# An iteration of 75 ticks in place of 83, in a software pipeline over images

### What is the reference?

```python
# layer 0: inverted residual
h = relu(bn(einsum('oc,bchw->bohw', w1, x)))          # 96 -> 576 channels
h = relu(bn(dwconv3x3(h, wdw)))                       # 3x3 by channel
x = x + bn(einsum('oc,bchw->bohw', w2, h))            # 576 -> 96
# layer 1
ca = channel attention from abs(rfft2(x)); sa = spatial attention from mean, l2, resized spectrum
y = x * ca * sa
aux = concatenate([y, coord, resize(abs(rfft2(y)).mean(1))], 1)     # 101 channels
offset = _conv(aux, off_w, off_b, (1, 1))             # 18 channels: 9 taps x (dx, dy)
gate = sigmoid(_conv(relu(_conv(aux, dg1_w, dg1_b, (1, 1))), dg2_w, dg2_b))
y_base = _conv(y, base_w, base_b, (1, 1))
sampled = _grid_sample_taps(y, px, py)                # bilinear, 9 taps per pixel
y_def = einsum('bcthw,oct->bohw', sampled, def_w.reshape(c, c, 9)) + def_b[None, :, None, None]
z = (1 - gate) * y_base + gate * y_def
out = relu(batchnorm(z) + x)                          # mean and variance over all images and pixels
```

### Which lines change?

The iteration has as many ticks as there are sampling parts. What sampling still has to do after its last part (transposes, products, mixing, turning back, statistics) is done in the first ticks of the next iteration, for the image `last`. Attention starts eight ticks earlier: its ticks 0 to 7 are the last eight ticks of the iteration before. Expansion starts at tick 60 in place of 73, and its second half is planned from age 34 in place of 37. One more iteration drains the pipeline.

```diff
-TICKS = N_TH + LAG_TURN
+TICKS = N_TH
-START = 73
-MIDDLE = 31
+AHEAD = 8
+START = 60
+MIDDLE = 28
+def attending(tick, at, old):
+    return (at, tick + AHEAD) if tick + AHEAD < TICKS else (old, tick + AHEAD - TICKS)
+
+def sampling(tick, lag, sa, last):
+    return (sa, tick - lag) if tick >= lag else (last, tick - lag + N_TH)
...
-    other = [1.8 if LAG_DVE <= t < N_TH + LAG_DVE else 0.2 for t in range(TICKS + DVE_LAG)]
+    other = [1.8] * TICKS
     for t, name, _ in ATTEND:
-        other[t + DVE_LAG] += {...}.get(name, 0)
+        other[(t - AHEAD + DVE_LAG) % TICKS] += {...}.get(name, 0)
...
-                iteration(*(Img(None, k) if 0 <= k < N else None for k in (i + 2, i + 1, i, i - 1)))
+                iteration(*(Img(None, k) if 0 <= k < N else None for k in (i + 2, i + 1, i, i - 1, i - 2)))
...
-            for i in range(N - 3, N + 1):
+            for i in range(N - 3, N + 2):
                 single(i)
...
# TensorE, and the other engines in the same manner
-            def iteration(new, old, at, sa):
+            def iteration(new, old, at, sa, last):
                 for tick in range(TICKS):
-                    if sa is not None:
-                        if 0 <= tick - LAG_PE < N_TH:
-                            turn_samples(sa, tick - LAG_PE)
-                        t, rest = divmod(tick - LAG_TAPS, 3)
-                        if rest == 0 and 0 <= t < NT:
-                            taps(sa, t)
-                        ...
+                    im, n = sampling(tick, LAG_PE, sa, last)
+                    if im is not None:
+                        turn_samples(im, n)
+                    im, n = sampling(tick, LAG_TAPS, sa, last)
+                    if im is not None and n % 3 == 0:
+                        taps(im, n // 3)
+                    ...
                     ex, age = expanding(tick, new, old)
                     ...
-                    if at is not None:
+                    im, age = attending(tick, at, old)
+                    if im is not None:
                         for st, name, j in ATTEND:
-                            if st == tick:
-                                attend(at, name, j)
+                            if st == age:
+                                attend(im, name, j)
```

More of the change, by code:

```diff
@@ L180, in expand_schedule @@
 def expand_schedule():
-    other = [1.8 if LAG_DVE <= t < N_TH + LAG_DVE else 0.2 for t in range(TICKS + DVE_LAG)]
+    other = [1.8] * TICKS
     for t, name, _ in ATTEND:
-        other[t + DVE_LAG] += {"rows_and_weights": 2.5, "corners": 0.4, "scale": 1.5, "cols0": 0.25, "cols1": 0.25, "pooled": 3.0}.get(name, 0)
+        other[(t - AHEAD + DVE_LAG) % TICKS] += {"rows_and_weights": 2.5, "corners": 0.4, "scale": 1.5, "cols0": 0.25, "cols1": 0.25, "pooled": 3.0}.get(name, 0)
     weight = [1.0] * (PART0[KT] * TAPS1)
@@ L442, in run @@
                 for p in range(2):
-                    iteration(Img(m, 3 + p), Img(m, 2 + p), Img(m, 1 + p), Img(m, p))
-            for i in range(N - 3, N + 1):
+                    iteration(Img(m, 3 + p), Img(m, 2 + p), Img(m, 1 + p), Img(m, p), Img(m, p - 1))
+            for i in range(N - 3, N + 2):
                 single(i)
@@ L459, in _ @@
             sp.dma_start(xb[:, 1, :], d["x"][1]).then_inc(s_x, 16)
-            def iteration(new, old, at, sa):
+            def iteration(new, old, at, sa, last):
                 for tick in range(TICKS):
-                    t, rest = divmod(tick - LAG_TURN - 1, 3)
-                    if sa is not None and rest == 0 and 0 <= t < NT and (t % 4 == 3 or t == NT - 1):
+                    im, n = sampling(tick, LAG_TURN + 1, sa, last)
+                    t, rest = divmod(n, 3)
+                    if im is not None and rest == 0 and (t % 4 == 3 or t == NT - 1):
@@ L466, in iteration @@
                         q = t // 4
                         w = min(ZCH, FLAT - q * ZCH)
-                        wait(sp, s_zev, sa.at(NT, t + 1))
-                        k = sa.slot(NZ, q, 2)
+                        wait(sp, s_zev, im.at(NT, t + 1))
+                        k = im.slot(NZ, q, 2)
                         sp.sem_inc(s_sturn, 1)
-                        sp.dma_start(z_d[sa.at(1)][:, q * ZCH:q * ZCH + w], zc[:, k, 0:w]).then_inc(s_zst[k], 16)
-                    if at is not None:
+                        sp.dma_start(z_d[im.at(1)][:, q * ZCH:q * ZCH + w], zc[:, k, 0:w]).then_inc(s_zst[k], 16)
@@ L473, in iteration @@
+                    im, age = attending(tick, at, old)
+                    if im is not None:
                         for st, name, j in ATTEND:
-                            if st != tick:
+                            if st != age:
                                 continue
                             if name == "scale" and j == 6 and new is not None:
-                                wait(sp, s_y, at.at(7, 7))
+                                wait(sp, s_y, im.at(7, 7))
                                 sp.sem_inc(s_sturn, 1)
-                                wait(sp, s_x1st, at.at(16, 16))
+                                wait(sp, s_x1st, im.at(16, 16))
@@ L481, in iteration @@
                                 sp.sem_inc(s_sturn, 1)
-                                sp.dma_start(xb[:, at.par, :], d["x"][new.at(1)]).then_inc(s_x, 16)
+                                sp.dma_start(xb[:, im.par, :], d["x"][new.at(1)]).then_inc(s_x, 16)
                             if name == "resize1":
-                                wait(sp, s_fev, at.at(N_F, F_USE["resize1", 0] + 1))
+                                wait(sp, s_fev, im.at(N_F, F_USE["resize1", 0] + 1))
                                 sp.dma_start(freq_d[:, :], fqmap[:, :]).then_inc(s_fqd, 16)
-                                wait(sp, s_fqd, at.at(16, 16))
+                                wait(sp, s_fqd, im.at(16, 16))
@@ L491, in iteration @@
                                 g = j // CT
-                                k = at.slot(NG, g, YR)
+                                k = im.slot(NG, g, YR)
                                 nt = j + 1 - CT * g
-                                wait(sp, s_dif, at.at(2 * NG, 2 * g + 2))
+                                wait(sp, s_dif, im.at(2 * NG, 2 * g + 2))
                                 if g == 0:
                                     sp.sem_inc(s_sturn, 1)
-                                    wait(sp, s_mul, at.at(N_TH, -N_TH))
+                                    wait(sp, s_mul, im.at(N_TH, -N_TH))
                                 row = CT * P * g
-                                sp.dma_start(corner_d[at.par][row:row + nt * P, :].rearrange("(t p) c -> p t c", p=P),
+                                sp.dma_start(corner_d[im.par][row:row + nt * P, :].rearrange("(t p) c -> p t c", p=P),
                                              cort[:, k, 0:nt, :, :].rearrange("p t a c -> p t (a c)")).then_inc(s_cor[k], 16)
@@ L778, in turn_z, with iteration @@
                 pe.transpose(y_bank[0:C, P:2 * P], zt[:, sa.slot(NT, t, 2), :], ident[:, :]).then_inc(s_ztr, 1)
-            def iteration(new, old, at, sa):
+            def iteration(new, old, at, sa, last):
                 for tick in range(TICKS):
-                    if sa is not None:
-                        if 0 <= tick - LAG_PE < N_TH:
-                            turn_samples(sa, tick - LAG_PE)
-                        t, rest = divmod(tick - LAG_TAPS, 3)
-                        if rest == 0 and 0 <= t < NT:
-                            taps(sa, t)
-                        t, rest = divmod(tick - LAG_TURN, 3)
-                        if rest == 0 and 0 <= t < NT:
-                            turn_z(sa, t)
+                    im, n = sampling(tick, LAG_PE, sa, last)
[4 more added lines that the diff above has]
+                        taps(im, n // 3)
+                    im, n = sampling(tick, LAG_TURN, sa, last)
+                    if im is not None and n % 3 == 0:
+                        turn_z(im, n // 3)
                     ex, age = expanding(tick, new, old)
@@ L996, in evacuate_z, with iteration @@
                 act.activation(zc[:, k, a * P:(a + 1) * P], y_bank[0:C, P:2 * P], ACT.Copy).then_inc(s_zev, 1)
-            def iteration(new, old, at, sa):
+            def iteration(new, old, at, sa, last):
                 for tick in range(TICKS):
[L1000 to L1005, removed]
+                    im, n = sampling(tick, LAG_PE, sa, last)
+                    if im is not None:
+                        samples(im, n)
+                    im, n = sampling(tick, LAG_TURN, sa, last)
+                    if im is not None and n % 3 == 0:
+                        evacuate_z(im, n // 3)
                     ex, age = expanding(tick, new, old)
@@ L1273, in iteration @@
                     for axis in range(2):
-                        if sa is not None and 0 <= tick - LAG_DVE < N_TH:
-                            lerp(sa, tick - LAG_DVE, axis)
+                        im, n = sampling(tick, LAG_DVE, sa, last)
```

(13 more changed lines are left out.)

### Where does the old version spend its time?

How to read it: one execution, slowest core, us unless ns; L and a number is a source line. 1 busy time by engine, 2 the same in 40 slices (tenths; PEclk the granted TensorE clock), 3 DMA queues, 4 the chain that set the end, 5 groups by cost and what they waited for, 6 DMA issues and landing times.

```text
span 13253.2 us, 225759 instructions
## 1 busy us (share of the span) xinstructions
PE 11160.4 (84%) x72518; PEld 9166.9 (69%) x72518; DVE 10476.7 (79%) x23249; ACT 5229.4 (39%) x10057; POOL 7956.7 (60%) x7204
## 2 busy tenths in 40 slices
PE   4899888889888898988888898898888889889840
PEld 1677677777767777776777777677777767777730
DVE  6688888888888888888888888888888878887542
ACT  2434443434444343444444344434434443443212
POOL 0166666667666666666666666666666666667750
PEclk7788777878778777877878787777888777788755
DMA  0154444445444444444444444444454444444569
GB/s 19 41 154 135 137 136 121 143 137 153 132 137 136 127 142 140 143 140 136 134 132 141 144 142 135 138 128 134 140 151 141 135 138 129 136 138 149 161 182 288
DMA packets 625532, 1830.83 MB, mean 138 GB/s; under 512 B 134439, under 2 KB 244527, under 8 KB 608950
## 3 DMA queue, kind: packets, MB, share of 16 engines
q0 software_dynamic: 460800, 1416.04, 36.6%
q1 hardware_dynamic: 163516, 399.67, 9.6%
HBM read 1534.82 MB, written 280.37 MB: 137 GB/s over the span
## 4 chain that ended last, share of the span: by engine, by line
PE 56%; DVE 20%; issue 9%; ACT 6%; DMA 6%; POOL 3%; SPq 0%; DVEq 0%; ACTq 0%; POOLq 0%
PE bank L753 13%; PE bank L773 9%; DVE sums L1106 8%; PE bank L599 6%; PE bank L588 5%; PE bank L765 4%; DVE gbuf L1238 4%; PE bank L689 3%; PE bank L629 3%; POOL gbuf L555 3%; PE bank L663 3%; DMA xb<-x_scratch 2%; DMA corner_scratch<-cort 2%; PE bank L648 2%; DMA gbuf<-corner_scratch,rowi 2%
## 5 line engine op out<-in xcount | busy, mean ns | idle before, releaser
L555 POOL DMA_INDIRECT gbuf<-corner_scratch,rowi x7200 | 7956.5, 1105 | 4876.8 <-PE bank L765 2307.0
L1238 DVE SCALAR_TENSOR_TENSOR gbuf<-gbuf,wts 128x192 f32<-128x192 f32 (+1 forms) x14400 | 4417.7, 361 | 493.3 <-DMA gbuf<-corner_scratch,rowi 459.5
L1106 DVE SCALAR_TENSOR_TENSOR sums<-hbuf,wdw,sums 128x784 f32<-128x784 f32 x3072 | 3174.0, 1033 | 66.2 <-issue 34.4
L753 PE MATMUL bank<-wc,aux 102*128 102x164 f32 x14400 | 2188.5, 308 | 11.5 <-DMA aux<-freq_scratch 11.5
L753 PEld LDWEIGHTS bank<-wc,aux 102*128 102x128 f32 x14400 | 2105.0, 195 | 100.1 <-DMA aux<-freq_scratch 15.9
L773 PE MATMUL bank<-wd,samp 97*128 97x96 f32 x14400 | 2135.8, 314 | 19.9 <-ACT zc L996 19.8
L773 PEld LDWEIGHTS bank<-wd,samp 97*128 97x128 f32 x14400 | 2083.0, 231 | 39.8 <-ACT samp L985 32.5
L985 ACT ACTIVATE samp<-bank 96x384 f32<-96x384 f32 x2400 | 1162.5, 484 | 1894.1 <-PE bank L765 1881.9
L588 PE MATMUL bank<-xb,w1t 96*128 96x392 f32 (+1 forms) x2240 | 1399.1, 717 | 433.4 <-ACT hbuf L836 403.2
L765 PE MATMUL bank<-ident,gbuf 128*96 128x128 f32 x7200 | 1422.2, 313 | 168.8 <-ACT samp L985 106.2
L836 ACT ACTIVATE hbuf<-bank,scb 128x392 f32<-128x392 f32 (+1 forms) x1024 | 706.8, 690 | 1464.7 <-PE bank L588 994.0
(11 more groups left out here) (155 smaller groups left out, 12037.1 us busy)
## 6 DMA issues: line engine op xcount, KB each, us to landing
corner_scratch<-cort SPq DMA_DIRECT2D x416, 384.0 KB
gbuf<-corner_scratch,rowi POOLq DMA_INDIRECT x7200
gbuf<-z_scratch SPq DMA_DIRECT2D x32, 1200.0 KB, 12.9
xb<-in_x SPq DMA_DIRECT2D x32, 1176.0 KB
x_scratch<-xb SPq DMA_DIRECT2D x32, 1176.0 KB, 6.3
xb<-x_scratch SPq DMA_DIRECT2D x32, 1176.0 KB, 16.8
out<-dwo SPq DMA_DIRECT2D x32, 1176.0 KB, 8.4
z_scratch<-zc SPq DMA_DIRECT2D x192, 192.0 KB, 3.1
```

Source lines behind the costliest of these rows:

```text
L555: pool.indirect_dma_start(out=gbuf[:, k, 4 * a:4 * a + 4, :].rearrange("p a c -> p (a c)"), out_offset=None, in_=corner_d[sa.par], in_offs ...
L753: mm = pe.matmul(bank[:, a * CO:(a + 1) * CO], aux[:, q:q + P], wc[:, tap, :], start=(tap == 0), stop=(tap == TAPS - 1))
L1106: dve.scalar_tensor_tensor(out=ends if tap == TAPS1 - 1 else acc, in0=hb[:, top:top + QUART, dx:dx + W], scalar=wdw[:, k, tap + 1:tap + 2] ...
L1238: ins = dve.scalar_tensor_tensor(out=to, in0=step, scalar=wts[:, sa.par, t, THIRD * th + a, axis:axis + 1], in1=to, op0=ALU.mult, op1=ALU.add)
```

### How fast was the old version?

| | |
|---|---|
| time, median of 3 runs | 13227.06 us (13216.12 to 13255.0) |
| the profiled execution, its own time | 13255.07 us |
| its span | 13253.2 us |
| TensorE busy (matmul) | 11160.4 us, 84% of the span |
| VectorE busy | 10476.7 us, 79% |
| GpSimd busy | 7956.7 us, 60% |
| ScalarE busy | 5229.4 us, 39% |
| mean granted TensorE clock | 0.783 |
| the chain that ended last, by engine | PE 56%, DVE 20%, issue 9%, ACT 6%, DMA 6%, POOL 3% |

### What did the forecast say?

Neither engine was taken as full; the limit moves between VectorE and TensorE. Of 40 us removed, 24 come back, so 16 us an iteration, about 500 us over 32 iterations, are saved: 12740 us, range 12540 to 13060 us.

### What happened to the run time?

The edit cost 1.8% of the run time.

The changed kernel takes 13466.49 us (median, 13453.47 to 13497.01), the kernel before 13228.99 us beside it; the ratio is 1.018 with a 95% interval of 1.0156 to 1.0204. It is slower. Every ratio further down is to the kernel before as measured beside that run, whose median varied a little (13228.99 to 13250.39 us).

The account below looks back on a forecast made before the run.

Parts of the forecast that it names:

- some 24 us of work come back, and 40 - 24 = 16 us are saved in an iteration: Whole iteration: the removed 40 us return about 24 us as longer VectorE-bound stretches, saving 16 us, to 366 us.
- The stretch of 40 us: Behind the last interpolation: VectorE limits with 36.3 of 40 us, GpSimd stands still 38.65 us; it goes as a stretch.
- 382 us with 314 us of VectorE's work: One iteration before the change, from 6044 us on: VectorE works 314 us, TensorE 336 us, neither full.
- VectorE's forecast share of 86%: In the forecast iteration of 366 us VectorE would be 86% busy, against 82% before and 94% from 6280 to 6380 us.
- VectorE's idle time at the small attention steps and at the last convolution tiles is filled in part: Two stretches with 24.6 and 14.2 us of idle VectorE, filled only in part, by the first half's steps beside index work.
- ScalarE holds up transposes, because the index work ends only two ticks before its scratch is overwritten: Border to the next image's row transforms: a stall taking back 16 us and 3 more an iteration, about 13320 us; slower 0.08.
- filling and draining change by a few ticks at most: Start and end of the pipeline: their length was to change by a few ticks at most.

### Why was the prediction wrong?

**The main cause.** The changed kernel is 1.8% slower because the work of the removed ticks brought two new waits with it. (Below, an "age" is a tick of the attention, counted from its start.) The ticks without interpolation were not free time: VectorE worked 36.7 of their 43.1 us, and 31.9 us of that went to the other ticks. First, ScalarE's wait until VectorE has left an expansion buffer moved from ticks with no sampling part close behind it to the first transforms (ages 0 to 7), among sampling parts: with the expanded channels evacuated in place, so that ScalarE waits for no buffer, the changed kernel took 13230.18 us, 0.9988 of the kernel before, and an iteration 8.0 us less, 7.9 of them at that place; the same edit in the kernel before gave 0.9989, nothing. Second, the projections of the expansion's second half moved between the last convolution tiles (ages 62 to 69), where TensorE works 45.2 of 49.8 us and VectorE has hardly a depthwise step: with the expansion's start moved from tick 60 to 65 and its half from 28 to 23, these eight ticks took 35.5 in place of 50.0 us and the kernel 13182.03 us (0.9935). With both edits it took 12937.71 us, 0.979 of the kernel before. So the shorter iteration with these two waits is 1.8% slower than the kernel before, and without them 2.1% faster, in a kernel that leaves out the expanded values.

**The step that failed: some 24 us of work come back, and 40 - 24 = 16 us are saved in an iteration.** VectorE's work stays the same, so 16 us saved had to be 16 us less of its idle time. The stretch of 40 us that the prediction took for the removed ticks held 3.7 us of it by its own rows (36.3 us were work); some 12 us elsewhere had to be filled, and the prediction took that for granted. Measured, 38.2 us were removed, of which 6.3 us were idle, and 45.2 us came back: 31.5 us of VectorE's work in the other stretches, and 13.7 us more of idle time in them.

That the 40 us predicted and the 38.2 us measured agree is luck in part. The prediction took the stretch from GpSimd's standstill (6044 to 6084 us). VectorE's ticks without interpolation lie earlier: it began to interpolate again at 6069.84 us, and the 40 us hold 24 instructions of that, which do not go:

```profile
L1238 DVE SCALAR_TENSOR_TENSOR gbuf<-gbuf,wts 128x192 f32<-128x192 f32 (+1 forms) x24 | 7.3, 360 | 0.0
```

The iteration was also taken a little short: 382 us with 314 us of VectorE's work, where full ones in the middle of the run have 388.3 and 322.2 us. VectorE's forecast share of 86% is near the 85% (321.8 of 377.1 us) that the kernel with both edits reached.

**The prediction: VectorE's idle time at the small attention steps and at the last convolution tiles is filled in part.** At the first (ages 21 to 27) it was, from 24.0 to 18.4 us; at the last tiles it grew, from 9.5 to 28.2 us. The prediction noted that the depthwise steps now end before the last tiles; it did not count that the projections, 15 us of TensorE in ages 62 to 65, come in at the same ticks. Before, those ages had none: the projections stood at ages 67 to 71, behind the tiles. The trace of the kernel before had a sign of this: of 24.6 us that VectorE idled at ages 21 to 27 of one iteration, 23.5 us were a wait for the first half's projections.

**The prediction's way to be slower: ScalarE holds up transposes, because the index work ends only two ticks before its scratch is overwritten.** ScalarE did hold up transposes, at that border, but for another reason: the wait was for the expansion buffer (10.2 us at ages 0 to 7 of one iteration, the longest 8.3 us). No wait for the index work shows among the long ones there. The same wait stood in the trace of the kernel before (7.2 us in one iteration, in the ticks without interpolation); the prediction put it at nothing, without a reason.

**The prediction: filling and draining change by a few ticks at most.** Right: 19.0 us more before the first interpolation, 7.2 us less behind the last.

**What stays open.** Moving the projections between the convolution tiles in the kernel before, with 83 ticks and a looser first half, made these ticks 7.1 us longer but the kernel faster (0.9958), since other stretches gave the time back. So that placement's cost is shown for the changed kernel, where the projections put back behind the tiles won 2.4% of the time before (ratio 1.018 to 0.9935), but how much of it belongs to the projections, how much to the depthwise steps that moved with them and how much to the lack of room in 75 ticks was not separated. Of the kernels that leave nothing out, the best with 75 ticks (0.9935, interval 0.9913 to 0.9957) and the best with 83 ticks (0.9958, 0.994 to 0.9976) cannot be told apart: that the shorter iteration itself wins, against a schedule of 83 ticks tuned as well, is not shown. The wait for the buffer was only taken away in a kernel whose depthwise steps get zeros; a third buffer, or a later evacuation, was not tried.

### What carries over to other kernels?

Before removing a stretch, ask which engine works in it and how full it is: here 85% of it was work that had to go somewhere (36.7 of 43.1 us), and a saving beyond the 6.3 us idle in it could only come out of idle time elsewhere. A wait that costs nothing where only one pipeline stage runs can become a wait of all stages when the same in-order engine has to serve them between; look for such waits in the stretch that goes. The Trainium skill's page "Perfetto Trace Analysis", section "Optimization Strategy", says that a kernel whose most-contended engine changes over time may gain by interleaving such stretches. Here the interleaving as first placed lost 1.8% (1.018); with the projections moved behind the convolution tiles it gained 0.65% (0.9935), and with the wait for the buffer gone too 2.1% (0.979).

### What was unexpected of the hardware?

TensorE stayed at the lower of its two levels while it was busy. Two stretches of one iteration of the changed kernel, within ages 8 to 20:

```profile
6200.00:6220.00 20.00, 19.11 (x126) 15.46 (x127) 19.54 (x44) 6.37 (x12) 10.83 (x11) 0.50 0.38 112
6220.00:6240.00 20.00, 19.91 (x134) 17.45 (x132) 19.23 (x36) 6.59 (x16) 10.73 (x11) 0.50 0.36 103
```

The granted clock is 0.50, 1.2 GHz, with matmuls on record for 39.0 of 40 us; in the 40 us before, with matmuls for 30.3 us, it was 0.76 in the mean. In these 40 us the matmuls of the sampled taps took 417 ns each, against 273 ns at the last convolution tiles of the kernel whose expansion starts at tick 65, with its half at 23, where the clock was 1.00. VectorE was as full (38.8 of 40 us), so the trace does not show that it cost time; no run here tests it.
